# Attention: the right half of a group's last sums moves into the next group, and the two copies of the sums are spread

### What does this kernel compute?

```python
# a                                              16 heads, head_dim 8, L = 1024
scores = jnp.einsum('bqhd,bkhd->bhqk', q, k) / math.sqrt(head_dim)
scores = scores + slopes[None, :, None, None] * bias[None, None]
probs = jax.nn.softmax(scores, axis=-1)
out = jnp.einsum('bhqk,bkhd->bqhd', probs, v).reshape(B, L, D)
# b
scores = jnp.einsum('bhsd,bhtd->bhst', q, k) / jnp.sqrt(jnp.asarray(D, x.dtype))
scores = scores * decay
attn = jax.nn.softmax(scores, axis=-1)
out = jnp.einsum('bhst,bhtd->bhsd', attn, v)
# c
corr = jnp.einsum('bthd,bThd->bhtT', x_centered, x_centered)
corr = jax.nn.softmax(corr, axis=-1)
out = jnp.einsum('bhtT,bThd->bthd', corr, xh)
```

### Which lines change?

For the last key tile of a group, the right half of the sums is now taken behind the second unit of the next group. A new semaphore `left_summed` tells VectorE when the left half is complete. In stages a and b the copy of the left half comes behind the adjustment of unit 4 of the next group and that of the right half behind unit 7; before, both came behind unit 2. The first left sums of a group wait for the left copy alone, and the first right sums for the right copy. TensorE's program for batch 0 is written out ahead of its loop over batches. In stage c VectorE has only the copies to do and takes each when its sums are complete.

```diff
--- before.py
+++ after.py
@@ -659,6 +659,7 @@
     UNITS = JT * GH
     NB = HG * UNITS
     SLOTS = 3
+    TAKE_AT = (4, 7)
     SIDE = SEQ // 2
     span = span or (lambda h, J: (0, SEQ))
 
@@ -682,6 +683,7 @@
         scored = k.sem(f"{tag}_scored")
         exped = k.sem(f"{tag}_exped")
         summed = k.sem(f"{tag}_summed")
+        left_summed = k.sem(f"{tag}_left_summed")
         o_out = k.sem(f"{tag}_o_out")
         adjusted = k.sem(f"{tag}_adjusted") if by_dve else None
         block = stack.enter_context(nc.Block())
@@ -748,9 +750,10 @@
                 last.then_inc(scored, 1)
 
             def sum_up(hg, J, c, b):
+                if J == 0:
+                    pe.wait_ge(o_out, b * (2 * HG) + (2 * hg + 3 + c))
                 if c == 0:
                     if J == 0:
-                        pe.wait_ge(o_out, b * (2 * HG) + (2 * hg + 4))
                         pe.wait_ge(v_set, b * HG + (hg + 1))
                     pe.wait_ge(exped, b * NB + (hg * UNITS + GH * (J + 1) + SLOTS))
                 for j in range(GH):
@@ -768,8 +771,10 @@
                                          stop=(J == meets[-1] and hi == right))
                 if c == 1:
                     last.then_inc(summed, 1)
-
-            def batch(b, final):
+                elif J == JT - 1:
+                    last.then_inc(left_summed, 1)
+
+            def batch(b, first, final):
                 for hg in range(HG):
                     for n in range(UNITS):
                         m = n + SLOTS
@@ -782,16 +787,22 @@
 
                         if n % GH == GH - 1:
                             sum_up(hg, n // GH, 0, b)
-                            if n + 1 == UNITS:
-                                sum_up(hg, n // GH, 1, b)
-                        if n % GH == 1 and n > GH:
-                            sum_up(hg, n // GH - 1, 1, b)
+                        if n % GH == 1:
+                            if n > GH:
+                                sum_up(hg, n // GH - 1, 1, b)
+                            elif hg:
+                                sum_up(hg - 1, JT - 1, 1, b)
+                            elif not first:
+                                sum_up(HG - 1, JT - 1, 1, b - 1)
+                if final:
+                    sum_up(HG - 1, JT - 1, 1, b)
 
             for n in range(SLOTS):
                 scores(0, n, 0)
-            with pe.Fori(0, BATCH - 1) as b:
-                batch(b, False)
-            batch(BATCH - 1, True)
+            batch(0, True, False)
+            with pe.Fori(1, BATCH - 1) as b:
+                batch(b, False, False)
+            batch(BATCH - 1, False, True)
 
         @block.scalar
         def _(act):
@@ -815,11 +826,13 @@
         def _(dve):
             dve.sem_inc(o_out, 4)
 
-            def take_sums(b, hg):
-                dve.wait_ge(summed, b * (HG * JT) + (hg * JT + JT + 2))
-                for c in range(2):
-                    dst = out_t[:, bass.ds(b + hg * BATCH, 1), c * BANK:(c + 1) * BANK].rearrange("p o q -> p (o q)")
-                    dve.tensor_copy(dst, o_ps[:, c, :]).then_inc(o_out, 1)
+            def take_sums(b, hg, c):
+                if c == 0:
+                    dve.wait_ge(left_summed, b * HG + (hg + 1))
+                else:
+                    dve.wait_ge(summed, b * (HG * JT) + (hg * JT + JT + 2))
+                dst = out_t[:, bass.ds(b + hg * BATCH, 1), c * BANK:(c + 1) * BANK].rearrange("p o q -> p (o q)")
+                dve.tensor_copy(dst, o_ps[:, c, :]).then_inc(o_out, 1)
 
             def adjust(b, hg, n):
                 J, j = divmod(n, GH)
@@ -840,21 +853,24 @@
             def batch(b, first):
                 for hg in range(HG):
                     if not by_dve:
-                        take_sums(b, hg)
+                        take_sums(b, hg, 0)
+                        take_sums(b, hg, 1)
                         continue
                     for n in range(UNITS):
                         adjust(b, hg, n)
-                        if n == SLOTS - 1:
+                        if n in TAKE_AT:
+                            c = TAKE_AT.index(n)
                             if hg:
-                                take_sums(b, hg - 1)
+                                take_sums(b, hg - 1, c)
                             elif not first:
-                                take_sums(b - 1, HG - 1)
+                                take_sums(b - 1, HG - 1, c)
 
             if by_dve:
                 batch(0, True)
                 with dve.Fori(1, BATCH) as b:
                     batch(b, False)
-                take_sums(BATCH - 1, HG - 1)
+                take_sums(BATCH - 1, HG - 1, 0)
+                take_sums(BATCH - 1, HG - 1, 1)
             else:
                 with dve.Fori(0, BATCH) as b:
                     batch(b, False)
```

### What does the profiler show before the change?

One profiled execution on the slowest core, in us unless ns is written; L12 is line 12 of the kernel. 1 busy time (PEld: TensorE's weight loads), 2 busy tenths in 40 slices (PEclk: granted clock), 3 DMA queues, 4 the chain that ended last, 5 costly groups with the idle time before them and its releaser, 6 DMA issues. The chain is left out here.

```text
span 3611.5 us, 55084 instructions
## 1 busy us (share of the span) xinstructions
PE 2940.0 (81%) x18300; PEld 1335.7 (37%) x18300; DVE 2250.9 (62%) x3797; ACT 2358.0 (65%) x3466; POOL 462.7 (13%) x320
## 2 busy tenths in 40 slices
PE   4588888799997458888879999967878743999997
PEld 2122222566665211111156666622236541111115
DVE  6477777677777746666767777667789865000004
ACT  5589888455443658989945544464633345999993
POOL 5000000000001300000000000035635331000002
PEclk9799999899998779999989999989989966999998
DMA  3444431000000443334200000000000003222210
GB/s 92 66 57 57 56 54 24 24 0 0 0 0 5 118 76 50 44 49 53 36 24 0 0 1 0 0 25 1 0 0 0 0 2 98 40 40 40 40 27 26
DMA packets 78673, 110.84 MB, mean 31 GB/s; under 512 B 11777, under 2 KB 42497, under 8 KB 77649
## 3 DMA queue, kind: packets, MB, share of 16 engines
q1 hardware_dynamic: 78480, 108.32, 18.0%
HBM read 80.59 MB, written 27.69 MB: 30 GB/s over the span
## 5 line engine op out<-in xcount | busy, mean ns | idle before, releaser
L809 ACT ACTIVATE b_direct_probs<-b_direct_s_ps 128x1024 f32<-128x1024 f32 x512 | 473.6, 1095 | 63.2 <-DVE b_direct_s_ps L833 58.6
L1447 ACT ACTIVATE m_mix_hidden<-m_mix_up_ps 128x512 f32<-128x512 f32 x512 | 305.7, 597 | 293.9 <-PE m_mix_up_ps L1391 293.7
L809 ACT ACTIVATE a_direct_probs<-a_direct_s_ps 128x1024 f32<-128x1024 f32 (+10 forms) x512 | 430.1, 940 | 86.4 <-DVE a_direct_s_ps L836 82.7
L809 ACT ACTIVATE c_att_probs<-c_att_s_ps 128x1024 f32<-128x1024 f32 x512 | 470.2, 1166 | 15.9 <-PE c_att_s_ps L746 13.7
L1399 PE MATMUL m_mix_down_ps<-m_w,m_mix_hidden 128*128 128x128 f32 x4096 | 474.8, 276 | 0.0
L1399 PEld LDWEIGHTS m_mix_down_ps<-m_w,m_mix_hidden 128*128 128x128 f32 x4096 | 467.2, 192 | 15.3 <-issue 15.3
L1391 PE MATMUL m_mix_up_ps<-m_mix_ZT,m_w 128*128 128x512 f32 x1024 | 470.4, 617 | 0.0
L833 DVE TENSOR_TENSOR b_direct_s_ps<-b_direct_s_ps,b_distance 128x512 f32<-128x512 f32 x512 | 333.0, 695 | 171.8 <-PE b_direct_s_ps L746 171.8
L836 DVE SCALAR_TENSOR_TENSOR a_direct_s_ps<-a_distance,a_slopes,a_direct_s_ps 128x512 f32<-128x512 f32 (+3 forms) x512 | 352.8, 732 | 140.0 <-PE a_direct_s_ps L746 138.1
L822 DVE COPY c_out_t<-c_att_o_ps 128x512 f32 x32 | 20.6, 686 | 477.0 <-PE c_att_o_ps L765 477.0
L765 PE MATMUL b_direct_o_ps<-b_direct_probs,b_v_cols 128*32 128x512 f32 x2048 | 279.5, 624 | 3.8 <-ACT b_direct_probs L809 3.8
(11 more groups left out here) (343 smaller groups left out, 3623.7 us busy)
## 6 DMA issues: line engine op xcount, KB each, us to landing
qk_parts<-b_qkv_parts SPq DMA_DIRECT2D x96, 128.0 KB, 2.4
qk_parts<-a_qkv_parts SPq DMA_DIRECT2D x48, 128.0 KB, 2.4
a_k_rows<-qk_parts SPq DMA_DIRECT2D x32, 192.0 KB
a_q_rows<-qk_parts SPq DMA_DIRECT2D x32, 192.0 KB
b_k_rows<-qk_parts SPq DMA_DIRECT2D x32, 192.0 KB
b_q_rows<-qk_parts SPq DMA_DIRECT2D x32, 192.0 KB
qk_parts<-c_split_parts SPq DMA_DIRECT2D x24, 256.0 KB, 3.6
c_k_rows<-qk_parts SPq DMA_DIRECT2D x32, 192.0 KB
```

The costliest lines, as they stand in the source:

```text
L809: act.activation(probs[:, J % 2, j, lo:hi], s_ps[:, slot(hg, n), lo:hi], ACT.Exp).then_inc(exped, 1)
L1447: act.activation(hidden[:, f, :], up_ps[:, f % UP_BANKS, :], ACT.Silu).then_inc(silu_done, 1)
```

### What were the times without the change?

| what | us |
|---|---|
| time, median of 3 runs | 3620.84 (3614.31 to 3624.82) |
| the profiled execution's own time | 3614.17 |
| its span in the trace | 3611.5 |
| PE, DVE, ACT busy over the span | 2940.0, 2250.9, 2358.0 |
| exponentials of stage a: busy, idle before them | 430.1, 86.4 (82.7 of it ended by VectorE) |
| exponentials of stage b: busy, idle before them | 473.6, 63.2 (58.6 of it ended by VectorE) |
| exponentials of stage c: busy, idle before them | 470.2, 15.9 (13.7 of it ended by TensorE) |
| copies of `o_ps` | 32 in each stage, 0.68 to 0.69 each |

### What was predicted before the run?

ScalarE's exponentials were taken to set the pace in stages a and b. Gains of 8 us (b), about 5 (a), 1 or 2 (batch steps) and a few (later breaks) were put at about 15 us: 3606 us, range 3588 to 3620.

### Faster or slower?

Run time went down by 1.2%.

The changed kernel takes 3575.01 us (median of 4 runs, 3570.52 to 3577.12) where the kernel before takes 3620.11 us (4 runs, 3614.31 to 3624.82): ratio 0.9875, 95% interval 0.9857 to 0.9892. It is 45 us faster; 15 us were forecast, and the time lies outside the range. The profiled execution has a span of 3573.7 us (3611.5 before), 37.8 us less; the profiled execution of before was the fastest of its four, and what follows accounts for these 37.8 us.

A forecast was written before the change was run, and what follows sets the result against it.

The forecast's parts named there:

- the later breaks: Stage b, where matmuls run at half speed: part of these ScalarE breaks should also go, a few us.
- the steps between batches: Three steps between batches: TensorE keeps its issue gap of 2.19 us there, and they bring 1 or 2 us.
- what is given back per group: Copy behind the eighth unit: first right sums start about 1 us late, so ScalarE loses about 0.9 us.
- The break of 1.67 us at unit 3 of a group: ScalarE's break once per 32 units in stage b, from last sums and both copies in one go; expected to go.
- the ends inside a batch: 12 inner group boundaries in stage b, times 0.7 us each, give 8 us.
- Stage a: Attention stage with breaks of 0.82 to 1.71 us per group; its inner boundaries give about 5 us.
- Stage c: Stage said to have no breaks to win, so no gain there.

### Why was the prediction right in its direction and too small by two thirds?

**The main cause.** In stages a and b, ScalarE's chain of exponentials broke at the end of every group of 32 units, because TensorE made all the last sums in one go and VectorE made both copies before it adjusted the next unit; and behind 8 of the 15 ends in stage b TensorE then ran at half speed, which brought further breaks. The change ends both. In stage b ScalarE's breaks fell from 41.0 to 12.8 us, and the stage from 514.9 to 486.6 us; that is 28.3 of the 37.8 us between the traces, and stage a gave 8.6. Of the forecast 15 us, the steps that failed are sizes: the later breaks ("a few us", measured 12.3 in b alone), the steps between batches (1 or 2 us, measured 4.6) and what is given back per group (0.9 us, measured 0.61). Its own terms (8, 5, 1 or 2 and a few) add up to some 17 us rather than 15.

**Right: where the break comes from, and that the new order removes it.** The break of 1.67 us at unit 3 of a group is gone everywhere in b: 26.1 us, 19.7 of it at the twelve ends inside a batch and 6.4 at the three steps between batches. It took both parts. With the sums moved and the first batch written out, but both copies left behind unit 2, the break grew to 2.03 us and the kernel took 3630.2 us; with the copies spread alone 0.65 us of it stayed and the kernel took 3608.8 us; with all of the change it took 3575.0 us.

**Right in kind, too large: the share given back at the copy behind the eighth unit.** The forecast was 0.9 us per group, by way of sums that start 1 us late and scores and adjustments that come late behind them. The sums wait 0.87 us, but what ScalarE loses is 0.61 us, at unit 8, whose exponential waits for the buffer that these sums free. Fifteen times 0.3 us is 4 us of error in b. That this copy's place is the cause is shown: with it behind unit 6 the break is gone and the kernel takes 3552.4 us.

**Mis-sized most: the later breaks at half speed, "a few us".** They add up to 12.3 us in b (2.6 at unit 8 and 9.7 elsewhere; 7.6 of it behind the three steps between batches), and all went. Behind most ends of groups TensorE stood still for about 2.3 us; at 8 of 15 ends its clock fell, sums took up to 1.94 instead of 1.06 us, and later breaks followed. At the other 7 ends, behind a pause as long, the clock stayed at 1.00; what decides between the two is not shown. The prediction named these breaks and gave no sum for their size. That they do not come without the pause is shown by the old kernel with idle matmuls put into that pause and nothing moved: no later break was left in b, the clock stayed at 1.00, and it took 3595.5 us, about 21 us less than before. Part of these 21 us belongs to a gap between batches that went as well. By itself that gap cannot be the cause of the half speed: with the first batch written out alone it was gone in b, the later breaks were not (11.5 us), and the kernel took 3613.0 us.

The Trainium skill says in "TensorE: Matmul & The Clock Gate", section "HAM oscillation — how this bites in real kernels", that pauses between bursts of matmuls send the engine back to its lower clock. The traces agree in part: the granted clock was 0.81 in a stretch behind a pause of 2.29 us before and 1.00 where the pauses were filled, but it was 1.00 too behind 7 pauses of the same length.

**Wrong: that the steps between batches keep TensorE's gap of 2.19 us and bring 1 or 2 us.** In b the three breaks of 2.22, 2.71 and 1.48 us at these steps are down to about 0.6 us each, so they brought 4.6 us. There the gap went when the first batch was written out, a part of the change that the prediction gave no weight. In a and c TensorE of the changed kernel still stands still at the one step back that is left in its loop, for 2.07 and 1.88 us.

**The sum for b.** Forecast: 8 us at the ends inside a batch, 1 or 2 at the steps between batches, and a few of later breaks. Measured by ScalarE's breaks: 12.3, 4.6 and 12.3 us, together 29.2 (26.1 us gone at unit 3 less 9.2 us new at unit 8, and 12.3 us of later breaks); the start of the stage took 0.9 us more, which leaves the 28.3.

**Missed: the loads behind the later copies.** In stage a the loads of the next group start with the right copy, now 5.8 us into the batch instead of 2.7. In the second and the fourth batch TensorE waited for them (2.10 and 2.60 us), and ScalarE lost 2.32 and 3.45 us, breaks that the kernel before does not have. Stage a was forecast at 5 us and gave 8.6 in spite of that: its twelve ends inside a batch alone gave 8.4 us (16.5 us of breaks gone at unit 3, 8.1 new at unit 8). **Stage c** was forecast unchanged; it took 473.7 us instead of 472.7.

### What carries over to other kernels?

A hand-over between two groups costs the slowest engine what the others do in one piece there; spreading that work over the next group pays in full only if producer and consumer are both spread: the moved sums without the spread copies made this kernel 0.4% slower, and the spread copies alone gave 0.2% of the 1.25%. Look, for each spread piece and for each load that waits for it, which instruction needs it first, and put it one step ahead of that: one unit's shift of a 0.68 us copy was worth 22.7 us here. And when a pause of TensorE is taken away, count the half-speed stretches behind it, over all of its repetitions, as part of the gain.

### What did the runs show of the hardware that was not expected?

- Pauses of TensorE, mostly of about 2.3 us, were followed by half speed at 8 of 15 ends of groups in stage b, with sums of up to 1.94 instead of 1.06 us, and at 7 ends by none; six useless matmuls in the pause, which split it into 0.63 and 0.20 us, made the whole kernel faster by 0.5%. What decides whether such a pause is followed by half speed stays open.
- TensorE showed gaps of 1.7 to 2.3 us, with nothing that it waited for, behind the step back of its loop in stages a and b of the kernel before, and none in stage c with the same loop. With filler matmuls they were gone in b and not in a; with the first batch written out they were gone in b, and one was left in a. The traces show one thing that separates the cases. In all 8 profiles, 20 of the 33 batches that begin with a step back have 7 or 8 transfers of 16 KB on queue 8, kind "instruction" (counted from 2 us before the batch's first exponential to 22 us before the next batch's; 8 and 8 in stage b of the kernel before), and at each of these 20 steps TensorE stands still for 1.6 to 2.4 us. The other 13 have no such transfer (among them stage c of the kernel before, stage b of the changed kernel and of those with fillers or with the first batch written out), and at none of these steps is there such a gap. So the gap goes with the loop's instructions being fetched again. That these are TensorE's instructions, and which program layout avoids it, is not shown. The same kernels with the first batch written out fetch again in stage c, where the kernel before does not.
